# A Mamba layer inside an audio-tower kernel: convolution taps, halves of the channels, output weights and direct terms rearranged

### Which function is being tuned?

```python
xn = layernorm(x) * gamma + beta
h  = silu(conv3(xn @ W_in.T))                 # per channel: 3 taps along the places, padded by one on each side
dt = softplus(relu(h @ W1.T + b1) @ W2.T + b2)
A_neg = -exp(A); safe_A = where(abs(A_neg) < 1e-5, 1, A_neg)
def step(state, (x_t, dt_t)):                 # along the 16 places
    dA = exp(A_neg * dt_t)
    state = dA * state + (dA - 1) / safe_A * dt_t * x_t
    y = sum_n(state * A) + D * x_t
out = x + y @ W_out.T
```

### What does the change do?

GpSimd no longer fills whole buffers, and no longer scales output weights: it zeroes three narrow columns after the norm's power. The padded copy is gone: ScalarE writes the middle tap straight from PSUM, and VectorE adds the two outer taps from PSUM into it. Each of the steps up to the scan is issued half by half with a semaphore count for each half; the terms of the normed residual (X1) and the coefficients move behind the convolution on VectorE. ScalarE scales the output weights of one state (128x128) behind each Exp of the scan loop. Y is gone: two more sets of scaled weights (WD, WC) let TensorE add the direct terms from hs and U ahead of the first state. The last copy, the transposes and the addition to the stream are done in two token halves, the copies by ScalarE and VectorE.

```diff
+        def rows_of(a, h):
+            return a[:, h, :].rearrange("p (b l) -> p b l", l=PLACES)
+
+        def w_out(h):
+            return w("w_out")[:, h * P:(h + 1) * P]
...
         @block.gpsimd
         def _(pool):
-            nc.gpsimd.memset(hpad[:, :, :, :], 0.0).then_inc(s["pads"], 1)
-            nc.gpsimd.memset(U[:, :, :, :], 0.0).then_inc(s["pads"], 1)
-            nc.gpsimd.memset(dA[:, :, :, :], 0.0).then_inc(s["pads"], 1)
             norm.power(pool)
-            pool.wait_ge(s["coef"], 1)
-            for h in range(HH):
-                wo = w("w_out")[:, h * P:(h + 1) * P].unsqueeze(1).broadcast_to([P, STATES, P])
-                k = coef[:, h, :].unsqueeze(2).broadcast_to([P, STATES, P])
-                nc.gpsimd.tensor_tensor(WA[:, h, :, :], wo, k, ALU.mult).then_inc(s["wa"], 1)
+            nc.gpsimd.memset(U[:, :, :, 0:1], 0.0).then_inc(s["pads"], 1)
+            nc.gpsimd.memset(U[:, :, :, PAD - 1:PAD], 0.0).then_inc(s["pads"], 1)
+            nc.gpsimd.memset(dA[:, :, :, 0:1], 0.0).then_inc(s["pads"], 1)
 
         @block.scalar
         def _(act):
+            a = nc.scalar.activation
             act.wait_ge(s["w"], 16)
-            nc.scalar.activation(ea[:, :], w("a"), ACT.Exp).then_inc(s["expa"], 1)
+            a(ea[:, :], w("a"), ACT.Exp).then_inc(s["weights"], 1)
+            for h in range(HH):
+                a(WD[:, h, :], w_out(h), ACT.Copy, scale=w("d")[:, h:h + 1]).then_inc(s["weights"], 1)
             for q in range(2):
                 act.wait_ge(s["xt"], q + 1)
-                nc.scalar.activation(xnT[:, q * HALF:(q + 1) * HALF], psA[:, q * HALF:(q + 1) * HALF], ACT.Identity,
-                                     bias=w("beta"), scale=w("gamma")).then_inc(s["xn"], 1)
-            act.wait_ge(s["h"], 1)
-            act.wait_ge(s["pads"], 1)
+                a(xnT[:, q * HALF:(q + 1) * HALF], psA[:, q * HALF:(q + 1) * HALF], ACT.Identity,
+                  bias=w("beta"), scale=w("gamma")).then_inc(s["xn"], 1)
             for h in range(HH):
-                nc.scalar.activation(hpad[:, h, :, 1:1 + PLACES],
-                                     psH[:, h, :].rearrange("p (b l) -> p b l", l=PLACES), ACT.Copy
-                                     ).then_inc(s["hcopy"], 1)
+                act.wait_ge(s["h"], h + 1)
+                a(conv[:, h, :, :], rows_of(psH, h), ACT.Copy, scale=w("conv")[:, 3 * h + 1:3 * h + 2]
+                  ).then_inc(s["tap"], 1)
             for h in range(HH):
                 act.wait_ge(s["conv"], h + 1)
-                nc.scalar.activation(hs[:, h, :], conv[:, h, :, :].rearrange("p b l -> p (b l)"), ACT.Silu
-                                     ).then_inc(s["hs"], 1)
-            act.wait_ge(s["d1ps"], 1)
-            nc.scalar.activation(d1[:, :], psA[0:RANK, :], ACT.Relu, bias=w("b1", RANK)).then_inc(s["d1"], 1)
-
-            act.wait_ge(s["mag"], 1)
-            nc.scalar.activation(mag[:, :, :], mag[:, :, :], ACT.Exp, scale=-1.0).then_inc(s["aord"], 1)
-            act.wait_ge(s["aord"], 1)
-            nc.scalar.activation(mag[:, :, :], mag[:, :, :], ACT.Ln, bias=1.0).then_inc(s["log"], 1)
-            act.wait_ge(s["dt"], 1)
+                a(hs[:, h, :], conv[:, h, :, :].rearrange("p b l -> p (b l)"), ACT.Silu).then_inc(s["hs"], 1)
+            for q in range(2):
+                half = slice(q * HALF, (q + 1) * HALF)
+                act.wait_ge(s["d1ps"], q + 1)
+                a(d1[:, half], psA[0:RANK, half], ACT.Relu, bias=w("b1", RANK)).then_inc(s["d1"], 1)
+            act.wait_ge(s["coef"], 1)
+            for h in range(HH):
+                a(WC[:, h, :], w_out(h), ACT.Copy, scale=csum[:, h:h + 1]).then_inc(s["wa"], 1)
+
+            for h in range(HH):
+                act.wait_ge(s["mag"], h + 1)
+                a(mag[:, h, :], mag[:, h, :], ACT.Exp, scale=-1.0).then_inc(s["aord"], 1)
+            for h in range(HH):
+                act.wait_ge(s["aord"], h + 1)
+                a(mag[:, h, :], mag[:, h, :], ACT.Ln, bias=1.0).then_inc(s["log"], 1)
             act.wait_ge(s["pads"], 3)
             for k in range(HH * STATES):
                 h, n = k % HH, k // HH
+                if k < HH:
+                    act.wait_ge(s["dt"], k + 1)
                 if k >= RING:
                     act.wait_ge(s["state"], k - RING + 1)
-                nc.scalar.activation(dA[:, k % RING, :, 1:SEG], dt[:, h, :].rearrange("p (b l) -> p b l", l=PLACES),
-                                     ACT.Exp, scale=aneg[:, h * STATES + n:h * STATES + n + 1]).then_inc(s["dA"], 1)
+                a(dA[:, k % RING, :, 1:SEG], rows_of(dt, h), ACT.Exp,
+                  scale=aneg[:, h * STATES + n:h * STATES + n + 1]).then_inc(s["dA"], 1)
+                a(WA[:, h, n, :], w_out(h), ACT.Copy, scale=coef[:, h, n:n + 1]).then_inc(s["wa"], 1)
             act.wait_ge(s["outps"], 1)
-            nc.scalar.activation(outT[:, :], psO[:, :], ACT.Copy).then_inc(s["outT"], 1)
+            a(outT[:, 0:HALF], psO[:, 0:HALF], ACT.Copy).then_inc(s["outT0"], 1)
 
         @block.vector
         def _(dve):
@@ -462,13 +472,16 @@
             o = Order(dve, s["cord"])
             norm.statistics(o, c.H, 1.0)
             norm.apply(dve, o, X2, c.H, 1.0, s["x2"])
-            for i in range(TILES):
-                ins = v.tensor_scalar(X1[:, i, :], c.H[:, i, :], norm.mean_var[:, i, 0:1],
-                                      norm.scales[:, 0, i:i + 1], ALU.subtract, ALU.mult)
-            o.after(ins)
-            o.after(v.tensor_tensor(c.H[:, :, :], c.H[:, :, :], X1[:, :, :], ALU.add))
-
-            dve.wait_ge(s["expa"], 1)
+
+            for h in range(HH):
+                k = w("conv")[:, 3 * h:3 * h + 3]
+                dve.wait_ge(s["tap"], h + 1)
+                o.after(v.scalar_tensor_tensor(conv[:, h, :, 1:PLACES], rows_of(psH, h)[:, :, 0:PLACES - 1], k[:, 0:1],
+                                               conv[:, h, :, 1:PLACES], ALU.mult, ALU.add))
+                v.scalar_tensor_tensor(conv[:, h, :, 0:PLACES - 1], rows_of(psH, h)[:, :, 1:PLACES], k[:, 2:3],
+                                       conv[:, h, :, 0:PLACES - 1], ALU.mult, ALU.add).then_inc(s["conv"], 1)
+
+            dve.wait_ge(s["weights"], 1)
             v.tensor_scalar_mul(aneg[:, :], ea[:, :], -1.0)
             o.after(v.tensor_scalar(tiny[:, :], ea[:, :], 1e-5, None, ALU.is_lt))
             o.after(v.tensor_scalar(safe[:, :], tiny[:, :], -1.0, 1.0, ALU.mult, ALU.add))
@@ -476,30 +489,27 @@
             o.after(v.tensor_tensor(safe[:, :], safe[:, :], tiny[:, :], ALU.add))
             o.after(v.reciprocal(inv[:, :], safe[:, :]))
             o.after(v.tensor_tensor(coef[:, :, :].rearrange("p h n -> p (h n)"), inv[:, :], w("a"), ALU.mult))
-            v.tensor_reduce(csum[:, :], coef[:, :, :], AX, ALU.add).then_inc(s["coef"], 1)
+            o.after(v.tensor_reduce(csum[:, :], coef[:, :, :], AX, ALU.add))
+            v.tensor_scalar_mul(csum[:, :], csum[:, :], -1.0).then_inc(s["coef"], 1)
+            for i in range(TILES):
+                ins = v.tensor_scalar(X1[:, i, :], c.H[:, i, :], norm.mean_var[:, i, 0:1],
+                                      norm.scales[:, 0, i:i + 1], ALU.subtract, ALU.mult)
+            o.after(ins)
+            o.after(v.tensor_tensor(c.H[:, :, :], c.H[:, :, :], X1[:, :, :], ALU.add))
 
             for h in range(HH):
-                k = w("conv")[:, 3 * h:3 * h + 3]
-                dve.wait_ge(s["hcopy"], h + 1)
-                o.after(v.tensor_scalar(conv[:, h, :, :], hpad[:, h, :, 1:1 + PLACES], k[:, 1:2], None, ALU.mult))
-                o.after(v.scalar_tensor_tensor(conv[:, h, :, :], hpad[:, h, :, 0:PLACES], k[:, 0:1],
-                                               conv[:, h, :, :], ALU.mult, ALU.add))
-                v.scalar_tensor_tensor(conv[:, h, :, :], hpad[:, h, :, 2:PAD], k[:, 2:3], conv[:, h, :, :],
-                                       ALU.mult, ALU.add).then_inc(s["conv"], 1)
-            dve.wait_ge(s["d2ps"], 1)
-            for h in range(HH):
-                last = v.tensor_scalar(z[:, h, :], psH[:, h, :], w("b2")[:, h:h + 1], None, ALU.add)
-            o.after(last)
-            v.scalar_tensor_tensor(mag[:, :, :], z[:, :, :], -1.0, z[:, :, :], ALU.mult, ALU.max).then_inc(s["mag"], 1)
-            dve.wait_ge(s["log"], 1)
-            o.after(v.scalar_tensor_tensor(dt[:, :, :], z[:, :, :], 0.0, mag[:, :, :], ALU.max, ALU.add))
+                dve.wait_ge(s["d2ps"], h + 1)
+                o.after(v.tensor_scalar(z[:, h, :], psH[:, h, :], w("b2")[:, h:h + 1], None, ALU.add))
+                v.scalar_tensor_tensor(mag[:, h, :], z[:, h, :], -1.0, z[:, h, :], ALU.mult, ALU.max
+                                       ).then_inc(s["mag"], 1)
             dve.wait_ge(s["pads"], 2)
             for h in range(HH):
-                last = v.tensor_tensor(U[:, h, :, 1:1 + PLACES], dt[:, h, :].rearrange("p (b l) -> p b l", l=PLACES),
```

(88 more changed lines are left out.)

### Where does the old version spend its time?

The page is one execution under the profiler, slowest core; times in us unless marked ns, Lnnn a source line. Parts: engine busy times, 40 slices in busy tenths (PEclk is TensorE's granted clock), DMA queues, the critical chain, the costliest instruction groups (busy, mean ns, idle before and its releaser), DMA issues. The chain is left out here.

```text
span 2378.8 us, 50143 instructions
## 1 busy us (share of the span) xinstructions
PE 2101.5 (88%) x21588; PEld 1402.9 (59%) x21588; DVE 1441.1 (61%) x2247; ACT 1035.3 (44%) x2028; POOL 414.1 (17%) x267
## 2 busy tenths in 40 slices
PE   5737768999689999866689999999999999999996
PEld 1112325788533333544557777777777777777775
DVE  6859675444445555265437666666667667576675
ACT  0024112332235555214445655555555555555553
POOL 0030051112000000011222112121222212122111
PEclk9968878999889999887889999999999999999998
DMA  9800013221130000000300000101001010000000
GB/s 390 373 9 0 22 51 90 73 74 39 73 92 0 0 0 0 16 10 20 136 1 1 21 37 21 37 1 56 1 21 37 21 37 1 21 37 1 1 1 10
DMA packets 24691, 108.80 MB, mean 46 GB/s; under 512 B 2724, under 2 KB 11972, under 8 KB 16832
## 3 DMA queue, kind: packets, MB, share of 16 engines
q1 hardware_dynamic: 24520, 106.26, 12.3%
HBM read 88.89 MB, written 0.56 MB: 38 GB/s over the span
## 5 line engine op out<-in xcount | busy, mean ns | idle before, releaser
L2590 PE MATMUL gh_psH<-gh_w,gh_zT 128*128 128x256 f32 x2048 | 517.5, 386 | 4.5 <-DVE gh_zT L2530 3.0
L2590 PEld LDWEIGHTS gh_psH<-gh_w,gh_zT 128*128 128x128 f32 x2048 | 359.1, 190 | 90.0 <-issue 54.9
L2419 POOL TENSOR_TENSOR gh_p<-gh_p,gh_tot 128x1600 f32<-128x1600 f32 x64 | 183.2, 2863 | 888.6 <-DVE gh_tot L2520 888.6
L2518 DVE TENSOR_REDUCE gh_tot<-gh_p 128x16 f32<-128x1600 f32 x64 | 116.5, 1820 | 298.6 <-ACT gh_p L2486 298.6
L2607 PE MATMUL gh_psR<-g_xT,gh_qkv 128*128 128x128 f32 x2048 | 250.5, 281 | 4.5 <-ACT gh_qT L2466 3.9
L2607 PEld LDWEIGHTS gh_psR<-g_xT,gh_qkv 128*128 128x128 f32 x2048 | 237.9, 192 | 25.8 <-issue 21.6
L2537 DVE TENSOR_REDUCE gh_dred<-gh_sq 128x128 f32<-128x2048 f32 x64 | 243.4, 3803 | 0.0
L2479 ACT ACTIVATE gh_pT<-gh_psR 100x512 f32<-100x512 f32 x256 | 146.0, 596 | 142.7 <-PE gh_psR L2643 142.7
L2474 ACT ACTIVATE gh_sq<-gh_zT 128x2048 f32<-128x2048 f32 x64 | 122.3, 1911 | 149.8 <-DVE gh_dred L2537 149.8
L2466 ACT ACTIVATE gh_qT<-gh_psR 128x512 f32<-128x512 f32 x256 | 152.8, 597 | 61.8 <-PE gh_psR L2607 61.8
L2511 DVE TENSOR_REDUCE gh_top<-gh_psS 128x16 f32<-128x1600 f32 x64 | 116.8, 1825 | 82.3 <-PE gh_psS L2629 82.3
(11 more groups left out here) (481 smaller groups left out, 3334.1 us busy)
## 6 DMA issues: line engine op xcount, KB each, us to landing
gene_ring<-in_genes SPq DMA_DIRECT2D x39, 1120.0 KB, 11.9
gh_w<-in_g_w SPq DMA_DIRECT2D x8, 2048.0 KB, 8.1
delta_y_rolled<-delta_y SPq DMA_DIRECT2D x32, 448.0 KB
gh_qkv<-in_g_qkv SPq DMA_DIRECT2D x8, 1161.0 KB, 5.2
lstm_w<-in_lstm SPq DMA_DIRECT2D x1, 4608.0 KB, 14.6
lstm_maskB<-lstm_mask_rows SPq DMA_DIRECT2D x4, 1024.0 KB, 13.5
delta_w<-in_delta SPq DMA_DIRECT2D x1, 1408.0 KB, 7.7
g_pre<-in_g_pre SPq DMA_DIRECT2D x1, 1405.0 KB, 6.2
```

Source lines behind the costliest of these rows:

```text
L2419: nc.gpsimd.tensor_tensor(PR[:, b, :, :, :], PR[:, b, :, :, :], tot[:, b, :, :].unsqueeze(3).broadcast_to([P, SPANS, 4, LATENT]), ALU.mult ...
L2590: ins = mm(psH[:, 0:FF2], zT[:, h, :, :].rearrange("p r t -> p (r t)"), W1[:, t.out_group, h, :], start=h == 0, stop=h == GHEADS - 1)
```

### How fast was the old version?

| what | before |
|---|---|
| median of 3 runs | 2388.5 us (2383.25 to 2388.92) |
| the profiled execution's own time | 2380.87 us |
| its span | 2378.8 us |
| TensorE matmul busy | 2101.5 us (88%) |
| VectorE (DVE) busy | 1441.1 us (61%) |
| ScalarE (ACT) busy | 1035.3 us (44%) |
| GpSimd (POOL) busy | 414.1 us (17%) |
| mean granted TensorE clock | 0.944 of full speed |
| Mamba layer, from its first to its last instruction | 123.56 to 269.74 us of the span |
| its 32 scans on VectorE | 74.2 us busy, 0.0 us idle before them |

### What was predicted before the run?

A serial chain around 32 unchanged VectorE scans bounds the layer, so only steps ahead and behind shorten: 4.4 - 0.5 + 9.0 + 4.7 + 6.8 = 24.4 us, from 2388.5 to 2364 us, between 2357 and 2372 in 8 of 10.

### What happened to the run time?

The kernel now needs 1.2% less time.

The changed kernel takes 2360.3 us (median of 4 runs, 2356.24 to 2361.48) against 2388.29 us before (4 runs): 28.0 us less, a ratio of 0.9884 with a 95% interval of [0.9866, 0.9902]. The profiled execution took 2360.53 us, its span is 2358.8 us. All of the gain that the traces can place lies in the Mamba layer.

| stage of the Mamba layer | before, us | after, us | gain, us |
|---|---|---|---|
| start to the first projection matmul | 13.43 | 9.31 | 4.12 |
| to the end of the second half's SiLU | 19.25 | 10.91 | 8.34 |
| to the first z (two dt projections and ReLU between) | 11.01 | 4.26 | 6.75 |
| to the first scan (softplus, U, dU) | 17.25 | 16.13 | 1.12 |
| the 32 scans | 74.20 | 74.21 | 0 |

A forecast was written before the change was run, and what follows sets the result against it.

The forecast's parts named there:

- Norm: Ahead of the projections: two eight-element operations drop to about 0.2 us each without GpSimd's fills, gaining 4.4 us; narrow fills cost 0.5.
- Convolution: Projection's end to second SiLU's end: 13.7 us become 4.7 without GpSimd's scaling, one tap on ScalarE, halves overlapped; gain 9.0.
- From SiLU to the first scan: Second SiLU's end to first scan, 28.3 us: overlapping halves takes about 1.2 us off each of four steps, 4.7 us.
- End: Last state's matmuls to the layer's end: 11.0 us become about 4.2 without Y, in token halves; gain 6.8.
- The other side: Scan loop: table loads around ScalarE's weight copies make states about 4 us, adding 54 us, 2418 us total; slower 0.03.

### Why was the prediction right, and where its terms were off?

The prediction was that the scans stay as they are and that only the serial steps ahead of and behind them shorten, by 24.4 us, from 2388.5 to 2364 us. Measured were 2360.3 us for the kernel, 28.0 less than before, and 27.1 us less in the layer. The 0.9 us between the two are within the spread of the runs (2383.25 to 2388.92 us before). The main cause of the outcome is just that: the serial chain around an unchanged scan loop became 27.1 us shorter (146.44 to 119.34 us), while the 32 scans took 74.20 us before and 74.21 after. Its largest parts are 9.0 us where GpSimd's fills and weight scaling no longer hold VectorE up (4.1 in the norm and 4.9 in the convolution), 6.75 us around the two projections for the step size dt, and 6.8 us at the end.

- **Norm, 3.9 us predicted** (two operations on eight elements freed from GpSimd's fills, less a little for the narrow ones): 4.1 measured. The two fell from 1.60 and 3.22 us to 0.17 each, and the narrow fills cost 0.27 us on the eight operations behind them. The prediction priced only VectorE's wait; the fills also stood ahead of the norm's power in GpSimd's own queue, which in the kernel before began it at 131.33 us, right behind the last fill (until 131.22) and VectorE's slow operation (until 131.25). With the fills whole but behind the power, VectorE's eight operations that write the normed tiles took 7.07 us instead of 2.41, so moving whole fills is not enough; whether narrow fills could have stayed ahead of the power, no run shows.
- **Convolution, 9.0 us predicted** from the projection's end (13.7 us to 4.7): there it is 13.8 to 5.0, a gain of 8.8. Of it, 4.9 us are GpSimd's weight scaling out of VectorE's way: with that part alone, two slow taps, of which the prediction named one, fell from 2.38 and 4.51 us to 0.75 and 1.28. How the rest divides between ScalarE's tap and the overlap of the halves is not shown. The projection itself ran 0.4 us longer, at a lower granted clock (0.62 against 0.67).
- **From SiLU to the first scan, 4.7 us predicted** ("about one half-width operation of 1.2 us off each of four steps"): 7.9 measured. This step of the prediction missed, in size and place. The softplus steps, where most of it was looked for, gave only 1.1 us, because VectorE is busy for most of them: its bias addition (z), magnitude, dt, U and dU take 12.5 of the 16.1 us in halves, and took 11.9 of 17.25 in whole; the halves shortened only its wait for Exp and Ln, from 5.2 to 3.6 us. The two dt projections with the ReLU between them gave 6.75: in halves, the first one starts before the second SiLU, and z starts as soon as the first half is through. Making every step from SiLU to the scan wait for both halves again cost 8.2 us, 6.3 of them around the projections. And the prediction left TensorE's clock out: before, TensorE idled 13.8 us ahead of the first dt projection, which ran at a granted clock of 0.60, mostly at 1.2 GHz, in 6.02 us; in the changed kernel's trace it ran at 1.00, 2.4 GHz, in 3.65 us. In the kernel before, with 14 more matmuls that kept TensorE busy through the convolution, the same projection took 3.65 us and the layer became 2.4 us shorter. So of the 6.75 us some 2.4 are the clock and 4.4 the halves. The clock's part is luck as far as the prediction goes: without it this step would have given about 5.5 us.
- **End, 6.8 us predicted:** 6.8 measured. With one copy, eight transposes and one addition again, and the direct terms still added ahead of the first state, the end took 5.8 us, against 4.5 in the changed kernel and 11.3 before: 5.5 us are the direct terms that no longer wait for the last scan, and 1.3 the two token halves.
- **The other side, 54 us for function-table loads on ScalarE, had its weight copies each needed one between two Exp:** it did not occur. A copy of 0.38 us follows each Exp with no load between, and the scans keep their pace. In the Trainium skill, ScalarE: Activation LUTs, the section "Table sets: the hidden batching unit" says that cheap functions, copy among them, are in every set; the trace agrees, with no load in 32 rounds.

The wait of VectorE for GpSimd has a known form. By the Trainium skill, SBUF — State Buffer, section "Who interferes with whom", the two share a port pair under an exclusive lock: VectorE's tensor_scalar can take both ports, and an operation with two SBUF inputs collides only with a GpSimd operation that reads. The traces agree on both: with whole fills behind the power, eight tensor_scalar operations waited for fills (7.07 us instead of 2.41) and a scalar_tensor_tensor did not (0.17 us beside a fill); in the kernel before, a scalar_tensor_tensor did wait for the weight scaling, which reads (4.51 us instead of 1.28).

What stays open is how much of the clock's 2.4 us a typical run of the changed kernel gets. Its trace shows 3.65 us for the first dt projection after 3.57 us of idle TensorE; the changed kernel with only its end in one piece, and the one with whole fills, show 5.34 us after the same idle time. Their input projection had been shorter, 5.30 and 5.14 us against 5.92, so the two stages together differ by about 1 us.

### What carries over to other kernels?

When one engine's loop sets a layer's time, the serial steps around it are where time can be won: issue them in halves so that each engine starts on the first while the second is still being made, and look for the gain where the steps lie on different engines. Before counting a shorter wait as gain, ask what TensorE does in it: here, taps that became 4.9 us shorter brought the layer only 2.5 us, because two projections behind them ran at half the clock for most of their time. And keep long GpSimd operations, fills too, away from the stretches in which VectorE is on the path.

### What did the runs show of the hardware that was not expected?

- A shorter idle time did not mean a better clock. With GpSimd's weight scaling gone from the kernel before, TensorE idled 8.85 us instead of 13.8, and the two dt projections became slower, 6.66 and 5.59 us instead of 6.02 and 3.70, at granted clocks of 0.54 and 0.65 instead of 0.60 and 1.00.
- A narrow fill costs more than its width suggests: 128 elements in each partition took 0.33 and 0.40 us, where 2,304, eighteen times as many, took 2.02.
